# Mixer: the turns of B over three banks and other steps, chunk sums a step earlier, the second norm later on VectorE

### What is the reference?

```python
x = L0_attn_inp                                    # (8, 512, 128)
x = x + mamba2(_layernorm(x))
x = x + ffn(_layernorm(x))                         # two layers, not touched here

# mamba2
logA = einsum('hoc,bthc->btho', W_logA, x)[..., 0] + b_logA[:, 0]
XBC = silu(einsum('hoc,bthc->btho', W_XBC, x) + b_XBC)
X, Bm, Cm = XBC[..., :ch], XBC[..., ch:ch + N], XBC[..., ch + N:]
cum = cumsum(swapaxes(logA, 1, 2), axis=-1)
diff = cum[..., :, None] - cum[..., None, :]
A_ss = where(causal, exp(where(causal, diff, 0.0)), 0.0)
G = einsum('bihn,bjhn->bhij', Cm, Bm)
Y = einsum('bhij,bjhc->bihc', A_ss * G, X)
gate = einsum('hoc,bthc->btho', W_gate, x) + b_gate
return (gate * Y).reshape(B, T, D) @ W_out.T + b_out
```

### Which lines change?

Six turns of `B` had gone into two banks of the ring; now three of them (0, 1, 4) go into `psI`, the bank of the norms' turns and the outputs. Turn 1 moves from step 0 to step 1 on PE. ACT's copies of the turns, in steps 0, 0, 2, 2, 3, 3, now stand in steps 1, 2, 3, 3, 4, 4. The chunk sums on PE move from step 1 to step 0. On DVE the second norm's pieces (centre, squares, variance, scaling), in steps 0, 0, 2, 4, now stand in steps 0, 3, 4, 6; its inverse root on POOL goes from step 2 to step 5. For the last sequence, two early pieces of the layers move one step on.

```diff
+TURNS_OF_B, COPIES_OF_B = {1: (1,), 2: (2, 3), 3: (4, 5)}, {1: (0,), 2: (1,), 3: (2, 3), 4: (4, 5)}
...
-    ring_banks = psP + psD + psG
-    later = [f"Bt{i}" for i in range(2)] + ["start", "fade"] + [f"Bt{i}" for i in range(2, 6)] + ["dS0", "dS1", "sT0", "sT1"]
-    held = [["B0", "X", "C5"] + later[0::2], ["B2", "B5", "C7"] + later[1::2], ["B4", "B7", "C6", "D0"],
-            ["B6", "C0", "C1", "D1"], ["B1", "C2", "C3", "G0"], ["B3", "C4", "G1"]]
+    ring_banks = psP + psD + psG + [psI]
+    held = [["B0", "X", "C5", "start", "Bt2", "Bt5", "dS1", "sT1"], ["B2", "B5", "C7", "fade", "Bt3", "dS0", "sT0"],
+            ["B4", "B7", "C6", "D0"], ["B6", "C0", "C1", "D1"], ["B1", "C2", "C3", "G0"], ["B3", "C4", "G1"],
+            ["Bt0", "Bt1", "Bt4"]]
...
+        if name == "Bt0":
+            has(eng, la_done, s)
+            has(eng, x1_done, s - 1)
+            return ring_banks[b]
...
         def turn_first(s):
-            has(pe, x1_done, s - 2)
-            has(pe, la_done, s - 1)
+            if s:
+                has(pe, bt_done, s - 1, 5)
             turn_norm(0, s)
...
             turn_B(0, s)
-            turn_B(1, s)
             for k in range(MH // 2):
...
-                if k == 1:
+                if k == 0:
                     chunk_sums()
-                if k in (2, 3):
-                    turn_B(2 * k - 2, s)
-                    turn_B(2 * k - 1, s)
+                for n in TURNS_OF_B.get(k, ()):
+                    turn_B(n, s)
...
                 step_of(early, k)
+                for n in COPIES_OF_B.get(k, ()):
+                    bank = ring_wait_full(act, f"Bt{n}", s)
+                    has(act, delta_done, s, 0)
+                    act.activation(B_tok[:, n // 2, (n % 2) * 512:(n % 2) * 512 + 512], bank[:, :],
+                                   ACT.Copy).then_inc(bt_done[1], 1)
                 if k == 1:
...
-                if k in (0, 2, 3):
-                    for n in ((0, 1), (), (2, 3), (4, 5))[k]:
...
-                if before and k == 2:
+                if before and k == 5:
                     inverse_root(1, s - 1)
...
         def second_squares(s):
-            norm(1, s, 1)
...
                 if before and k == 0:
-                    second_squares(s - 1)
+                    norm(1, s - 1, 1)
...
-                if before and k == 2:
-                    norm(1, s - 1, 2)
                 if after and k == 3:
                     norm(0, s + 1, 3)
+                if before and k == 3:
+                    second_squares(s - 1)
                 if before and k == 4:
+                    norm(1, s - 1, 2)
+                if before and k == 6:
                     norm(1, s - 1, 3)
...
-        return {3: early, MH // 2 - 1: bias_taken}, main, pe_end
+        return {4: early, MH // 2 - 1: bias_taken}, main, pe_end
...
-        early = {3: early_tokens, 4: early_keys, 7: early_tables}
+        early = {3: early_tokens, 5: early_keys, 7: early_tables}
```

More of the change, by code:

```diff
@@ L140, in mixer_phase @@
     own = cst[:, C_OWN:C_OWN + 256].rearrange("p (a b) -> p a b", b=32)
-    ring_banks = psP + psD + psG
-    later = [f"Bt{i}" for i in range(2)] + ["start", "fade"] + [f"Bt{i}" for i in range(2, 6)] + ["dS0", "dS1", "sT0", "sT1"]
-    held = [["B0", "X", "C5"] + later[0::2], ["B2", "B5", "C7"] + later[1::2], ["B4", "B7", "C6", "D0"],
-            ["B6", "C0", "C1", "D1"], ["B1", "C2", "C3", "G0"], ["B3", "C4", "G1"]]
-    place = {name: (b, u) for b in range(6) for u, name in enumerate(held[b])}
+    ring_banks = psP + psD + psG + [psI]
+    held = [["B0", "X", "C5", "start", "Bt2", "Bt5", "dS1", "sT1"], ["B2", "B5", "C7", "fade", "Bt3", "dS0", "sT0"],
+            ["B4", "B7", "C6", "D0"], ["B6", "C0", "C1", "D1"], ["B1", "C2", "C3", "G0"], ["B3", "C4", "G1"],
+            ["Bt0", "Bt1", "Bt4"]]
+    place = {name: (b, u) for b in range(len(held)) for u, name in enumerate(held[b])}
     uses = [len(names) - (names[-1][0] in "DG") for names in held]
-    ring_full = [sem(f"m_ring_full{b}") for b in range(6)]
+    ring_full = [sem(f"m_ring_full{b}") for b in range(len(held))]
     def counted(name, n):
@@ L238, in own_bank @@
     def own_bank(eng):
-        has(eng, x1_done, NB - 2)
+        has(eng, bt_done, NB - 1, 5)
     def ring_freed(eng):
@@ L292, in tensor @@
         credit(pe, "pe")
-        for b in range(6):
+        for b in range(len(held)):
             pe.sem_inc(ring_full[b], uses[b])
@@ L819, in summed, with squared @@
             norm(1, NB - 1, 0)
+        def squared():
+            norm(1, NB - 1, 1)
+            second_squares(NB - 1)
         over_sequences(dve, first, body, early)
         return {"combine": combined, "out": lambda: add_output(NB - 1), "sums": summed,
-                "squares": lambda: second_squares(NB - 1), "variance": lambda: norm(1, NB - 1, 2),
+                "squares": squared, "variance": lambda: norm(1, NB - 1, 2),
                 "norm": lambda: norm(1, NB - 1, 3)}
```

### Where does the old version spend its time?

How to read it: one execution, slowest core, us unless ns; L and a number is a source line. 1 busy time by engine, 2 the same in 40 slices (tenths; PEclk the granted TensorE clock), 3 DMA queues, 4 the chain that set the end, 5 groups by cost and what they waited for, 6 DMA issues and landing times.

```text
span 1028.8 us, 28753 instructions
## 1 busy us (share of the span) xinstructions
PE 960.9 (93%) x11010; PEld 713.2 (69%) x11010; DVE 829.3 (81%) x1621; ACT 701.7 (68%) x1238; POOL 645.6 (63%) x509
## 2 busy tenths in 40 slices
PE   5999999999997779999999999999999999999987
PEld 2656766766666567677776877777768777777765
DVE  3487787787869789888889888888888888888763
ACT  4677587587684466686776867867768577676663
POOL 1424534533637776787777877878778778786830
PEclk9999899899989899999999999999999999999999
DMA  3400000000001210010101011101011111111000
GB/s 111 131 5 6 2 6 6 2 6 6 3 25 49 52 33 17 23 27 18 32 17 27 23 27 24 28 17 33 17 24 37 27 33 30 25 36 35 22 18 21
DMA packets 21026, 27.82 MB, mean 27 GB/s; under 512 B 3292, under 2 KB 13084, under 8 KB 20508
## 3 DMA queue, kind: packets, MB, share of 16 engines
q1 hardware_dynamic: 20892, 25.98, 9.9%
HBM read 8.18 MB, written 2.10 MB: 10 GB/s over the span
## 4 chain that ended last, share of the span: by engine, by line
PE 53%; POOL 13%; DVE 11%; issue 10%; ACT 9%; DVEq 0%; POOLq 0%; ACTq 0%
PE f_bank L1110 14%; PE m_G L453 5%; POOL f_ssq L1546 5%; PE f_bank L1296 5%; PE f_bank L1153 4%; PE f_bank L1319 4%; POOL f_rot L1550 3%; PE m_Y L339 3%; DVE f_hT_rest L1592 2%; POOL f_rot L1537 2%; PE f_bank L1281 2%; ACT m_CT L553 2%; DVE f_ssq L1732 2%; DVE m_AG L791 2%; ACT f_probs L1445 2%
## 5 line engine op out<-in xcount | busy, mean ns | idle before, releaser
L1537 POOL TENSOR_TENSOR f_rot<-f_rot,f_by_sin 128x512 f32<-128x512 f32 x128 | 169.4, 1327 | 113.8 <-DVE f_by_sin L1725 113.8
L622 POOL TENSOR_SCALAR_AFFINE_SELECT m_AG<-m_AG 128x512 f32<-128x512 f32 x128 | 97.4, 783 | 161.5 <-DVE m_AG L791 161.3
L1546 POOL TENSOR_TENSOR f_ssq<-f_ssq,half_neg 128x16 f32<-128x16 f32 x64 | 187.5, 2929 | 5.3
L1550 POOL TENSOR_TENSOR f_rot<-f_rot,f_ssq 128x1024 f32<-128x1024 f32 x64 | 121.8, 1903 | 10.0 <-POOL f_ssq L1546 1.3
L791 DVE TENSOR_TENSOR m_AG<-m_G,m_decay 128x512 f32<-128x512 f32 x128 | 82.3, 684 | 49.5 <-PE m_G L453 46.8
L1776 DVE TENSOR_REDUCE f_top<-f_bank 128x4 f32<-128x512 f32 x128 | 87.8, 686 | 24.0 <-PE f_bank L1319 24.0
L1722 DVE TENSOR_TENSOR f_rot<-f_bank,f_cos 128x512 f32<-128x512 f32 x128 | 87.5, 683 | 18.7 <-ACT f_sq L1438 18.6
L1438 ACT ACTIVATE f_sq<-f_bank 128x512 f32<-128x512 f32 x128 | 75.9, 593 | 36.2 <-PE f_bank L1110 29.2
L1451 ACT ACTIVATE f_V_here<-f_bank 128x512 f32<-128x512 f32 x64 | 38.3, 599 | 87.3 <-PE f_bank L1110 87.3
L1110 PE MATMUL f_bank<-f_wqkv_first,f_hT_first 128*128 128x512 f32 x192 | 95.1, 495 | 0.0
L1778 DVE TENSOR_TENSOR f_less<-f_bank,f_top 128x512 f32<-128x512 f32 x128 | 88.5, 692 | 4.4
(11 more groups left out here) (168 smaller groups left out, 2433.3 us busy)
## 6 DMA issues: line engine op xcount, KB each, us to landing
f_V_prev<-f_V_here SPq DMA_DIRECT2D x112, 130.0 KB, 2.3
f_w<-wf SPq DMA_DIRECT2D x2, 1557.0 KB, 7.3
X<-x SPq DMA_DIRECT2D x8, 256.0 KB, 2.9
out<-X SPq DMA_DIRECT2D x7, 256.0 KB, 2.8
m_w_whole<-wm SPq DMA_DIRECT2D x1, 1096.0 KB, 7.0
m_of_i<-m_cum_parts SPq DMA_DIRECT2D x48, 8.0 KB
m_of_j<-m_cum_parts SPq DMA_DIRECT2D x48, 8.0 KB
const<-consts SPq DMA_DIRECT2D x1, 720.0 KB, 4.4
```

Of the source, the lines that this page charges most:

```text
L622: pool.affine_select(ag, ag, pattern=[[0, NT], [1, P]], compare_op=ALU.is_ge, fill=0.0, base=0, channel_multiplier=-1).then_inc(causal_don ...
L1537: pool.tensor_tensor(rot[:, u % 2, part], rot[:, u % 2, part], by_sin[:, part], ALU.add).then_inc(rot_done[0], 1)
L1546: pool.tensor_tensor(rnorm[:, :], ssq_c[:, :], half_neg[:, :], ALU.pow).then_inc(rnorm_done[0], 1)
L1550: pool.tensor_tensor(heads, heads, rnorm[:, :].unsqueeze(2).broadcast_to([P, 2 * HEADS, DH]), ALU.mult).then_inc(unit_done[0], 1)
```

### How long did it take before?

| what | before |
|---|---|
| time, median of 3 runs | 1034.58 us (1030.57 to 1035.27) |
| time of the profiled execution | 1030.66 us |
| its span | 1028.8 us |
| mixer's part of the span, about | 330 us |
| PE, DVE, ACT, POOL busy, whole span | 93%, 81%, 68%, 63% |
| PE busy in 144 to 182 us (one sequence) | 35.53 of 38.00 us, granted clock 1.00 |
| PE busy in 182 to 219 us (the next sequence) | 34.92 of 37.00 us, granted clock 0.91 |
| chain that ended last, by engine | PE 53%, POOL 13%, DVE 11%, issue 10%, ACT 9% |

### Faster or slower?

New time over old: 0.9876, so faster.

The changed kernel takes 1019.67 us (median of 4 executions, 1017.32 to 1024.2), the kernel before 1032.57 us (4 executions, 1029.81 to 1035.27): a ratio of 0.9876, 95% interval 0.9848 to 0.9904. That is 10 to 16 us less. With the later experiments the kernel before ran 22 and 14 times more, with medians of 1031.08 and 1030.70 us.

The account below looks back on a forecast made before the run. A ring of PE's products, DVE's AG and the same banks was to bound the heads' steps, elsewhere PE itself. Some 0.5 us a sequence, 4 us in eight, with about as many clock falls, gave 1030.0 us, range 1022.5 to 1035.5.

Parts of the forecast that it names:

- the count of the clock's falls: Steps 2 and 3 of about half the sequences: about as many falls, perhaps fewer; three fewer would give 1024 us.
- The price of 2.2 us: A sequence that loses TensorE's full clock in steps 2 and 3 is about 2.2 us longer, read from the timelines.
- The two windows that the forecast compared: PE busy 3.43 of 4.00 us at clock 0.56 in one sequence, 3.44 at 1.00 in the sequence before.
- ACT's wait for a freshly turned (transposed) B: Ahead of step 3's decay ACT stands 1.14 us; copies one step later bring the decay about 1 us earlier, gaining 0.4-0.5 us.
- step 0 (0.2 us): ACT's two copies stand ahead of the decay whose end releases AG; without them 0.2 us is gained.
- step 6: On DVE the norm's 0.80 us scaling goes ahead of the states' 1.08 us, filling the step with AG; costs 0.1-0.2 us.
- The sum by order: Gains in the heads' steps less step 6's charge: some 0.5 us a sequence, 4 us in eight, less in the last.

### Why was the prediction wrong?

The prediction was 1030.0 us, within 1022.5 to 1035.5; the time is 1019.67 us.

- **The step that failed: the count of the clock's falls.** The forecast was "about as many falls, perhaps fewer", and three fewer were priced at 1024 us. In the trace of before, three of sequences 1 to 6 fell and lost 2.22, 2.22 and 1.05 us, and sequence 7 fell too (0.50 granted from 300 to 304 us); in the trace after, none of sequences 1 to 7 did. The price of 2.2 us held for two of the three. The count failed, because it looked at PE's work in steps 0 to 2 of the eight heads' steps of a sequence alone and found it the same. What changed was PE's waiting: steps 0 and 2 lost 0.32 and 0.52 us in which AG (DVE's product of `G` and the decay) or PE's differences came late. So in the thin stretch, where PE has the least to do, PE was busy 3.51, 3.24, 3.33 and 3.50 of 4.00 us in four windows in a row before, and 3.27, 3.31, 3.87 and 4.00 after. The two windows that the forecast compared, 3.43 us busy at a clock of 0.56 and 3.44 at 1.00, were not alike: the slow one holds 34 instructions against 48, as products at half clock stay busy longer (2.08 us for sixteen against 1.16).

  That PE's idling is the cause was shown on the kernel before: 13 useless transposes a sequence, laid into PE's gaps with no other change, brought 1031.08 down to 1023.80 us, and in its trace every one of sequences 1 to 5, of which three had taken 37.5 to 38.6 us, takes 36.5. The Trainium skill, page "TensorE: Matmul & The Clock Gate", section "A second HAM failure mode: psum-queue depth-cycling", tells of a PE that "micro-idles between MM groups frequently enough that HAM oscillates" (HAM is the page's name for what gates the clock). The trace of before agrees, with gaps of 0.38 and 0.57 us ahead of two groups of products in sequence 4, behind the second of which the clock went to 0.50.

  For the changed kernel the same cause is inferred. Four more transposes in its step 1 saved nothing (1022.12 against 1019.67 us), and neither trace has a fall in sequences 1 to 6. But density alone does not tell which sequence falls: before, sequence 3 kept 1.00 and sequence 4, with the same work, did not, and with ACT's copies put back a trace went without a fall in sequences 1 to 6 though PE was busy 13.43 of 16 us in its thin stretch, against 13.58 before. That stays open.
- **Right: ACT's wait for a freshly turned (transposed) B makes the decay of step 3 late, and PE waits for it (0.4 to 0.5 us).** With the turns and copies alone, step 3 went from 3.47 to 2.96 us and the period from one sequence to the next from 36.41 to 35.91. In the whole change the same half microsecond shows in step 2 (3.16 to 2.64 us), as AG of step 3 comes earlier too, and step 3 stays at 3.48. Put back alone, ACT's copies took the whole gain away: 1030.80 against 1019.67 us, with a period of 36.7 against 35.6 us.
- **Wrong in cause, small in size: step 0 (0.2 us) was put down to ACT's two copies.** It was DVE's squares of the second norm. With the copies moved and the norm left, step 0 stayed at 2.96 us; with the norm moved alone it went to 2.64 to 2.73. The same norm's variance in step 2 also stood ahead of AG of step 3. On DVE in the kernel before, sequence 3, AG follows each of them without a gap (L705 the squares, L665 and L667 the variance, L791 AG):

```profile
147.08 1.00 DVE L705 TENSOR_TENSOR m_csq<-m_centred 128x512 f32<-128x512 f32 x1
148.01 1.28 DVE L791 TENSOR_TENSOR m_AG<-m_G,m_decay 128x512 f32<-128x512 f32 x2
...
152.70 0.67 DVE L665 TENSOR_REDUCE norm_ends<-m_csq 128x4 f32<-128x512 f32 x1
153.41 0.47 DVE L667 TENSOR_SCALAR norm_ends<-norm_ends 128x4 f32<-128x4 f32 x1
153.79 1.27 DVE L791 TENSOR_TENSOR m_AG<-m_G,m_decay 128x512 f32<-128x512 f32 x2
```

So ACT and DVE held the same point together: the norm alone brought nothing (1031.11 against 1031.08 us), the turns alone 6.7 us, the whole change 11.4 us by the same 1031.08.
- **Wrong: step 6 was charged 0.1 to 0.2 us for the norm's scaling, which DVE now makes there.** It stayed at 3.30 us, as DVE still waits 0.30 us there for PE.
- **The sum by order** was therefore 0.79 us a sequence (36.41 to 35.62) and not 0.5, or 4.7 us in the six sequences 1 to 6, where "4 us in eight" was forecast. The turns and copies alone gave 0.50 of it; the other 0.29 came with the norm's and the chunk sums' new steps. The chunk sums' step was never changed alone.

So the main cause of the measured outcome is twofold: the steps lose the waits for ACT's copies and DVE's norm, 0.79 us a sequence, which the runs show; and the clock no longer falls in sequences 1 to 7 of the mixer, which is worth 5.5 us in sequences 1 to 6 by the two traces. That filling PE's gaps ends such falls was shown on the kernel before (7.3 us); that the closed gaps end them in the changed kernel is inferred.

### What carries over to other kernels?

An engine that stands in its queue for fresh work delays all that follows it there, so put such a copy a step behind its maker, and look for a second engine that holds the same point: moving one of two holders may bring nothing. Where sequences with the same work differ by whole microseconds, look at the granted clock before anything else; filler matmuls that nobody reads, laid into PE's gaps, tell on the chip what the gaps cost, and price a change that closes them. Count PE's density over the whole thin stretch, not over the steps that the change names, and don't expect it to tell which sequence falls.

### What did the runs show of the hardware?

More work made the kernel faster: 13 transposes a sequence cost 0.08 us in step 3 and gave 7.3 us back in all, as the granted clock stayed at 1.00 from 64 to 316 us. Equal work does not fall equally: with the second norm alone moved, a sequence in which PE was busy 13.13 of 16 us (136 to 152 us) kept its clock, while three of sequences 1 to 6 of that trace lost it. This is the last of the three, windows of PE:

```profile
252.00:256.00 4.00, 2.57 (x42) 0.98 0.00 0
256.00:260.00 4.00, 4.00 (x31) 0.50 0.00 0
260.00:264.00 4.00, 4.00 (x39) 0.67 0.02 6
```

The clock falls behind a window in which PE was busy 2.57 of 4.00 us, and PE is then busy the whole of the next two, with 0.50 (1.2 GHz) granted in the first. A full PE there is a slow PE.
